# First self-attention of a decoder layer: engine loops replaced by a written-out order of tile steps

## What was changed

The loops over tiles and pairs go. Every step becomes a function of the tile t (and the pair g) that does nothing where that tile does not exist, and each engine's queue is one written list of steps, unrolled over n, in which each step has its own distance to n. The arithmetic, the tiles and their buffers stay; waits on semaphores that the new order needs are added, and their values are constants. quantise_q is cut in four steps (add_q_bias, scale_q, round_q, repeat_q). The other steps that the lists call (score, transpose_p, weigh, maximum and so on) keep their instructions. The diff, without their changed heads:

```diff
-        Q_TRANSPOSED_AT = (5,6)
-        def tiles(eng, body):
-
-
-            body(0, 0)
-            with eng.Fori(0, TILES // 2 - 1) as i:
-                body(2 * i + 1, 1)
-                body(2 * i + 2, 0)
-            body(TILES - 1, 1)
-
-        def is_last(t):
-            return isinstance(t, int) and t == TILES - 1
-
-        def is_first(t):
-            return isinstance(t, int) and t == 0
-
-        def pair(t, par, g):
-
-            if g >= HG and is_last(t):
-                return None
-            return (t + g // HG if g // HG else t), (par + g // HG) % 2, g % HG, t * HG + g
+        def exists(t):
+            return 0 <= t < TILES
...
             load_columns(0)
-            load_rows(0, 0)
+            load_rows(0)
             load_columns(1)
-            load_rows(1, 1)
             load_columns(2)
-            with sp.Fori(0, TILES // 2 - 2) as i:
-                for par in range(2):
-                    load_columns(2 * i + (3 + par))
-                    store(2 * i + par)
-                    load_rows(2 * i + (2 + par), par)
-            load_columns(TILES - 1)
-            for par in range(2):
-                store(TILES - 4 + par)
-                load_rows(TILES - 2 + par, par)
-            for t in (TILES - 2, TILES - 1):
-                store(t)
+            load_columns(3)
+            load_columns(4)
+            load_rows(1)
+            for n in range(TILES):
+                load_columns(n + 5)
+                store(n)
+                load_rows(n + 2)
...
-            def body(t, par, half, splits=True):
-
-                if splits:
-                    split(t + 2)
-                add_bias(par, half)
-                if not is_first(t):
-                    inverse_deviation(t - 1)
-
-            split(0)
-            split(1)
-            body(0, 0, 0)
-            with pool.Fori(0, TILES // 2 - 2) as i:
-                body(2 * i + 1, 1, i)
-                body(2 * i + 2, 0, i + 1)
-            for t in range(TILES - 3, TILES):
-                body(t, t % 2, t // 2, t + 2 < TILES)
-            inverse_deviation(TILES - 1)
+            for n in range(TILES + 4):
+                add_bias(n - 3)
+                split(n)
+                inverse_deviation(n - 4)
...
-            def body(t, par):
-                for g in range(HG):
-                    v = t * HG + g
-                    ahead = pair(t, par, g + 2)
-                    if ahead:
-                        score(*ahead)
-                    if not is_first(t) and g == 3:
-                        transpose_o(t - 1)
-                    if g == Q_TRANSPOSED_AT[0] and not is_last(t):
-                        transpose_q(t + 1, 0)
-                    for i in range(2):
-                        if g in (0, 1) and not is_last(t):
-                            project(t + 1, (2 * g + i,))
-                        if g in (4, 5) and not is_first(t):
-                            project_out(t - 1, (2 * (g - 4) + i,))
-                        if i == 0:
-                            transpose_p(g, v)
-                            if g >= 2:
-                                weigh(t, g - 2, v - 2)
-                            elif not is_first(t):
-                                weigh(t - 1, HG - 2 + g, v - 2)
-                    if g == Q_TRANSPOSED_AT[1] and not is_last(t):
-                        transpose_q(t + 1, 1)
-
             pe.wait_ge(ident_ready, 9)
-            project(0, (0, 1, 2, 3))
-            transpose_q(0, 0)
-            transpose_q(0, 1)
-            score(0, 0, 0, 0)
-            score(0, 0, 1, 1)
-            tiles(pe, body)
-            for g in (HG - 2, HG - 1):
-                weigh(TILES - 1, g, (TILES - 1) * HG + g)
-            transpose_o(TILES - 1)
-            project_out(TILES - 1, (0, 1, 2, 3))
+            for n in range(TILES + 4):
+                transpose_p(n - 4, 6)
+                score(n - 3, 2)
+                transpose_p(n - 4, 7)
+                project(n - 1, (1,))
+                score(n - 3, 3)
+                weigh(n - 4, 5)
+                transpose_p(n - 3, 0)
+                weigh(n - 4, 6)
+                weigh(n - 4, 7)
+                transpose_p(n - 3, 1)
+                score(n - 3, 4)
+                transpose_o(n - 4)
+                score(n - 3, 5)
+                project(n - 1, (2,))
+                transpose_p(n - 3, 2)
+                weigh(n - 3, 0)
+                score(n - 3, 6)
+                transpose_p(n - 3, 3)
+                weigh(n - 3, 1)
+                project_out(n - 4, (0,))
+                transpose_q(n - 2, 0)
+                score(n - 3, 7)
+                project(n - 1, (3,))
+                weigh(n - 3, 2)
+                weigh(n - 3, 3)
+                project_out(n - 4, (1,))
+                transpose_p(n - 3, 4)
+                project_out(n - 4, (2,))
+                score(n - 2, 0)
+                transpose_p(n - 3, 5)
+                transpose_q(n - 2, 1)
+                score(n - 2, 1)
+                project(n, (0,))
+                project_out(n - 4, (3,))
+                weigh(n - 3, 4)
...
-            def exponentials(par, g, v):
+            def exponentials(t, g):
+                if not exists(t):
+                    return
+                par, v = t % 2, t * HG + g
+                if g == 0:
+                    wait(act, rden_ready, t - 1)
                 act.wait_ge(nmax_ready, v + 1)
...
-            def body(t, par):
-                for g in range(HG):
-                    ahead = pair(t, par, g + 1)
-                    if ahead:
-                        exponentials(*ahead[1:])
-                    if g or not is_first(t):
-                        copy_p((g - 1) % HG, t * HG + g - 1)
-                    if g == 3 and not is_first(t):
-                        copy_o(t - 1)
-                    for i in range(2):
-                        if g == Q_TRANSPOSED_AT[i] and not is_last(t):
-                            copy_q(t + 1, 1 - par, i)
-
             act.wait_ge(ident_ready, 9)
-            for i in range(2):
-                copy_q(0, 0, i)
-            exponentials(0, 0, 0)
-            tiles(act, body)
-            copy_p(HG - 1, TILES * HG - 1)
-            copy_o(TILES - 1)
+            for n in range(TILES + 2):
+                exponentials(n - 1, 1)
+                copy_p(n - 2, 6)
+                copy_p(n - 2, 7)
+                copy_q(n - 1, 1)
+                exponentials(n - 1, 2)
+                exponentials(n - 1, 3)
+                copy_p(n - 1, 0)
+                copy_o(n - 2)
+                copy_p(n - 1, 1)
+                exponentials(n - 1, 4)
+                copy_p(n - 1, 2)
+                exponentials(n - 1, 5)
+                copy_p(n - 1, 3)
+                copy_q(n, 0)
+                exponentials(n - 1, 6)
+                exponentials(n - 1, 7)
+                copy_p(n - 1, 4)
+                copy_p(n - 1, 5)
+                exponentials(n, 0)
...
-            def quantise_q(t, par, part):
-
-                if part == 0:
-                    head.at(t)
-                    dve.wait_ge(q_proj, t + 1)
-                    nc.vector.tensor_tensor(q_f[:, :], qp_ps[:, :], bq[:, :], ALU.add).then_inc(q_read, 1)
-                    dve.wait_ge(q_read, t + 1)
-                    head(nc.vector.tensor_reduce(q_am[:, :], q3, axis=AX.X, op=ALU.max, apply_absolute_value=True))
-                if part == 1:
-                    head.settle()
-                    head(nc.vector.tensor_scalar(q_t[:, :], q_am[:, :], SCALE / 127.0, 1e-8, ALU.mult, ALU.max))
-                    head.settle()
-                    head(nc.vector.tensor_scalar(q_s[par][:, :], q_t[:, :], 1.0, None, ALU.mult))
-                    head(nc.vector.reciprocal(q_r[:, :], q_t[:, :]))
-                    head.settle()
-                    head(nc.vector.tensor_scalar(q_r[:, :], q_r[:, :], SCALE, None, ALU.mult))
-                if part == 2:
-                    head.settle()
-                    head(nc.vector.tensor_tensor(q3, q3, q_r[:, :].unsqueeze(2).to_broadcast([P, HEADS1, HD1]), ALU.mult))
-                    head.settle()
-                    head(nc.vector.tensor_scalar(q_f[:, :], q_f[:, :], MAGIC, MAGIC, ALU.add, ALU.subtract))
-                    head.settle()
-                    wait(dve, qT_done, 2 * t)
-                    head(nc.vector.tensor_scalar(q_rep[:, :, 0, :], q3, 127.0, -127.0, ALU.min, ALU.max))
-                    head.settle()
-
-                    nc.vector.tensor_copy(q_rep[:, :, 1:3, :],
-                                          q_rep[:, :, 0:1, :].to_broadcast([P, HEADS1, 2, HD1])).then_inc(q_int, 1)
...
-            def add_residual(t, par):
+            def add_residual(t):
+                if not exists(t):
+                    return
+                par = t % 2
                 dve.wait_ge(x_added, t + 1)
                 wait(dve, y_out, 16 * t)
                 dve.wait_ge(out_proj, t + 1)
...
```

(279 more changed lines are left out.)

## The program it belongs to

```python
q = (x @ Wq + bq).reshape(1, B * N, H, hd)          # 2048 tokens, 16 heads of 32
kv = (cond @ Wkv + bkv).reshape(1, -1, 2, H, hd)    # 256 keys
...
q = _fq_sym(q, axis=-1)
k = _fq_sym(k, axis=-1)
v = _fq_sym(v, axis=2)
attn = jnp.einsum('bhqd,bhkd->bhqk', q, k)
attn = jax.nn.softmax(attn.astype(jnp.float32), axis=-1)
attn = _fq_unsigned(attn, axis=-1)
out = jnp.einsum('bhqk,bhkd->bhqd', attn, v)
out = jnp.transpose(out, (0, 2, 1, 3)).reshape(B, N, C)
return out @ Wp + bp
...
x = _layernorm(x + _L0_attn_ref(...), axis=-1)
```

## Where the time went without the edit

| | |
|---|---|
| time, median of 3 runs | 2911.97 us (2911.82 to 2914.41) |
| the profiled execution: time, span | 2914.78 us, 2913.0 us |
| instructions in the span | 45886 |
| busy over the span: PE, DVE, ACT, POOL | 86%, 66%, 54%, 36% |
| stretch 140 to 200 us: PE, DVE, ACT busy | 45.46, 47.21, 43.50 us |
| stretch 420 to 460 us: PE, DVE, ACT busy | 9.64, 20.17, 13.31 us |

### One profiled run, no edit

The page is one execution under the profiler, slowest core; times in us unless marked ns, Lnnn a source line. Parts: engine busy times, 40 slices in busy tenths (PEclk is TensorE's granted clock), DMA queues, the critical chain, the costliest instruction groups (busy, mean ns, idle before and its releaser), DMA issues. The chain is left out here.

```text
span 2913.0 us, 45886 instructions
## 1 busy us (share of the span) xinstructions
PE 2501.0 (86%) x15656; PEld 2108.3 (72%) x15672; DVE 1918.8 (66%) x3277; ACT 1561.1 (54%) x3866; POOL 1045.3 (36%) x1085
## 2 busy tenths in 40 slices
PE   4777761059999999999999969995899989999998
PEld 3455541059999998888888858874799868888886
DVE  4787868857878787777776659875799841222222
ACT  1777756637777777666666654321577721211211
POOL 1222213135666666555555530142244311111111
PEclk7778875579999999999999989996999999999999
DMA  2010105674444343434333115443132041223112
GB/s 94 26 32 32 43 27 197 217 253 134 131 126 136 122 138 111 132 103 131 106 104 102 59 43 167 118 113 106 58 103 75 16 136 58 102 80 107 58 58 87
DMA packets 205305, 294.36 MB, mean 101 GB/s; under 512 B 45264, under 2 KB 136016, under 8 KB 196816
## 3 DMA queue, kind: packets, MB, share of 16 engines
q1 hardware_dynamic: 205104, 291.77, 30.9%
HBM read 228.68 MB, written 63.05 MB: 100 GB/s over the span
## 5 line engine op out<-in xcount | busy, mean ns | idle before, releaser
L1214 PE MATMUL at_pq_ps<-pw_w_hi,at_xq 128*128 128x512 f32 x512 | 214.9, 420 | 64.2 <-DMA at_xq<-xs 55.3
L2515 POOL TENSOR_TENSOR s_a_r<-s_a_f,s_a_r 128x512 fp32r<-128x512 f32 x64 | 82.7, 1292 | 458.8 <-ACT s_a_r L2594 458.8
L1383 ACT ACTIVATE at_e<-at_s_ps,at_nmax 128x256 f32<-128x256 f32 x512 | 237.2, 490 | 1.2 <-DVE at_nmax L1550 1.2
L2677 DVE TENSOR_TENSOR s_a_f<-s_g_s,s_u_ps 128x512 f32<-128x512 f32 x64 | 44.0, 687 | 286.2 <-PE s_u_ps L2546 262.7
L1393 ACT CAST at_pT_hi<-at_pT_ps 128x1024 fp32r<-128x1024 f32 x128 | 130.5, 1019 | 183.2 <-PE at_pT_ps L1297 183.2
L1443 POOL TENSOR_TENSOR at_q_rs<-at_q_var,at_half 128x4 f32<-128x4 f32 x128 | 128.7, 1006 | 251.3 <-DVE at_q_var L1506 251.3
L1550 DVE TENSOR_REDUCE at_nmax<-at_s_ps 128x4 f32<-128x1024 f32 x128 | 156.8, 1225 | 88.5 <-PE at_s_ps L1280 82.9
L1214 PE MATMUL at_pq_ps<-pw_w_lo,at_xq 128*128 128x512 f32 x512 | 204.9, 400 | 0.0
L1450 POOL TENSOR_TENSOR at_k_rs<-at_k_var,at_half 128x2 f32<-128x2 f32 x128 | 145.9, 1140 | 158.5 <-DVE at_k_var L1513 158.4
L2535 PE MATMUL s_g_ps<-ff_xT,s_w 128*128 128x512 f32 x768 | 192.0, 399 | 9.5 <-DVE s_w L2605 9.5
L2546 PE MATMUL s_u_ps<-ff_xT,s_w 128*128 128x512 f32 x768 | 189.1, 395 | 0.0
(11 more groups left out here) (290 smaller groups left out, 7805.1 us busy)
## 6 DMA issues: line engine op xcount, KB each, us to landing
at_xkv<-xs SPq DMA_DIRECT2D x64, 1024.0 KB, 5.0
at_xq<-xs SPq DMA_DIRECT2D x64, 512.0 KB, 3.8
ff_xT<-xnT SPq DMA_DIRECT2D x32, 1024.0 KB, 6.5
xs<-qi_xo SPq DMA_DIRECT2D x32, 512.0 KB, 4.2
cat<-at_cat SPq DMA_DIRECT2D x128, 128.0 KB, 1.8
s_yb<-cat SPq DMA_DIRECT2D x64, 256.0 KB, 2.9
s_raw<-in_wproj SPq DMA_DIRECT2D x32, 256.0 KB, 3.2
xnT<-s_xT SPq DMA_DIRECT2D x16, 512.0 KB, 3.3
```

The lines of the kernel that those rows point to most:

```text
L1214: last = nc.tensor.matmul(pq_ps[j][:, :], xq[d % NX][:, k, tok], w[:, par, k, 0:QC], start=(k == 0 and y == 0), stop=(k == KB - 1 and y == 1))
L1383: last = nc.scalar.activation(e[u][:, i, :], s_ps[:, i, :], ACT.Exp, bias=nmax[u][:, i:i + 1], accum_out=den[u][:, i:i + 1])
```

## Expected

The prediction took the first self-attention to be bound by the order in its queues, engines waiting in turn for one another. From 2912 us it took 40 for fifteen steady tiles and added 5 at the start: 2877 us, range 2846 to 2913.

## On the chip

Run time stayed within half a per cent, up by 0.21%.

| | before | with the change |
|---|---|---|
| median (range, runs) | 2912.62 us (2908.65 to 2920.99, 20) | 2919.93 us (2913.2 to 2924.19, 20) |
| ratio to before, 95% interval | | 1.0021 (1.0014 to 1.0029) |
| span of the profiled execution | 2913.0 us | 2915.4 us |
| first and last normalisation of a tile in stage 1 | 114.5, 430.4 us | 115.4, 430.6 us |

What follows compares the result with a forecast made beforehand.

Steps and rivals of the forecast that it cites:

- which queues can set the pace: First self-attention: bound by queue order, VectorE, TensorE and ScalarE waiting in turn for one another; no engine full.
- 2.7 us saved on each of fifteen tiles: Steady part of the first self-attention: 19.5 us a tile, 2.7 us less; fifteen tiles give 40 us.
- the 5 us at the start: Start of stage 1: first scores behind the second tile's projection, a GpSimd split and part of a projection; 5 us once.
- The slower way that it named: Stage 1: residual addition ahead of next maximum awaits late output projection; 1 us a tile longer, 2932 us; slower 0.13.
- The waits that the prediction wanted shortened: First self-attention, in 230 us: VectorE 38.9 us for scores, ScalarE 31.8 for scaled maxima, TensorE 41.1 for rounded probabilities.
- 2 us of idle time in a tile of 19.5 us: VectorE, first self-attention: about 2 us of its 4.7 us idle time per tile remains, with only two score tiles.
- VectorE's work at 17.5 us a tile: First self-attention: VectorE busiest, 181.46 us of 230, 17.5 us a tile; the change removes no engine's work.

## Afterwards

### Why the prediction was wrong

**Main cause.** The prediction was 2877 us, 35 us faster; the change measured 2919.93 us, 0.2% slower than before. The new order closed a loop over all engines that brings one tile a turn. GpSimd adds the bias to a row tile (a tile of x for the residual addition) before it splits the next tile of x for the projection to q, the load of that row stands in SyncE's list behind the store of a finished tile, that store needs the tile's normalisation, and the normalisation comes after the output projection, which on TensorE stands behind the projection that needs the split. Each turn took 24.1 us, where a tile took 22.2 us before. The kernel before also loaded the row behind the store, but its GpSimd list had the split ahead of the bias addition. Opened at either of two places, by one swap of two lines, the changed kernel took 2838.56 us (row load ahead of the store) and 2838.59 us (split ahead of the bias addition). Opened here means that the loop stays, but by an estimate from its rows then allows a tile in 11 or 12 us, less than the 17.1 us that a tile took. So the loop cost about 81 us (2919.93 - 2838.56), a little more than the 75 us by which the new order with the row load moved is faster than before (2913.69 us for the kernel before in the same comparison, ratio 0.9748, 0.9731 to 0.9765).

**The step that failed: which queues can set the pace.** The prediction took the middle of the stage to be bound by VectorE, TensorE and ScalarE waiting for one another, and summed 2.7 us saved on each of fifteen tiles, 19.5 us a tile instead of 22.2 us. GpSimd's split and a load are in its sum once, in the 5 us at the start; what their queues cost in the steady part it put at nothing, without a reason. In place of 19.5 us a tile took 24.1 us. GpSimd's busy share, 50.05 of 230 us before, is no such reason: with the change GpSimd is busy even less, 44.22 us, and its queue sets the pace, since it waited 108.2 us in that stretch for row tiles with the split behind it. The split's own wait in the same list is 0.8 us. Here the split has no wait and the bias addition in front of it has all of it, so the order of the queue is what delays the split, as the swap of the two showed. The Trainium skill's page "TensorE: Matmul & The Clock Gate", section "Architectural detail: the array is 16× 32×32, not 1× 128×128", says that ScalarE's and VectorE's queues are strictly first in, first out and GpSimd's is so for each of its cores; the rows for GpSimd agree, the bias addition beginning at 219.36 us after 11.99 us of waiting and the split at 220.70 us.

**The slower way that it named.** It named the residual addition standing ahead of the next maximum while it waits for a late output projection, and priced it at 1 us a tile. That wait is there, 75.2 us in ten tiles, 7.5 us each. But it is the loop's echo on VectorE, not a cause: with the row load moved, and VectorE's list as it was, the residual addition waited only once for the projection in the whole execution, 4.1 us. That a tile got slower by 24.1 - 22.2 = 1.9 us, near the price of 1 us, is luck: the wait that was named is the right one, but what makes it is not on VectorE.

**What was right, and too small.** The waits that the prediction wanted shortened were shortened: VectorE's for scores from 38.9 to 4.7 us and ScalarE's for maxima from 31.8 to 1.8 us in 230 us, and TensorE's for rounded probabilities went from 41.1 us to nothing that its matmuls show. The prediction allowed VectorE 2 us of idle time in a tile of 19.5 us. With the loop open a tile took 17.1 us, VectorE and ScalarE both 94% busy (169.29 and 169.19 of 180 us). The forecast of 2.7 us saved a tile would have been 5.1 us. The prediction also held VectorE's work at 17.5 us a tile, more than the whole of such a tile. It is less in the new order: 149.54 us in 230 us at 24.1 us a tile are 15.7 us, and 169.29 us in 180 us at 17.1 us a tile are 16.1 us. The same instructions got shorter, the rounding of probabilities 418 ns in the mean (426 ns with the row load moved) where it took 505 ns; why is not shown.

**The term for the start.** 5 us were counted for the second tile's projection ahead of the first scores; the rows named for it show the split, but no projection. The first scores began at 65.4 us, and at 66.1 us before, so this term was nothing.

**Why the total hardly moved.** The store of the first tile came 0.8 us later than before (115.99 against 115.20 us), that of the twelfth 25 us later (383.69 against 358.74 us), and the last one level again (431.14 against 430.95 us). So the turns of the loop lost those 24 us, and the last four tiles gave them back: behind the last split the loop no longer binds, and they took 47.5 us where they took 72.2 us before. How much of that comes from work that was done ahead before the loop closed, such as a first residual addition at 102.0 us instead of 111.6 us, the runs do not part.

**The form of the code.** Before's order with its hardware loops written out took 2912.46 us, 0.9995 (0.9985 to 1.0005) of before's time. The missing branches explain nothing of the result beyond this interval.

### What to carry to other kernels

When steps are reordered, follow one tile through all queues, the idle ones and the one that issues DMAs too, and look for a way from a tile's last step back to a next tile's first: each such loop, divided by the tiles between its ends, is a lower bound on the time of a tile. A load that only needs a free buffer should not be issued behind a store that needs a finished result, and a producer for the bottleneck should not stand behind an instruction that waits for such a load; here mending either of the two was enough. In a trace, a long wait once a tile on every engine, with no engine full, was the sign of such a loop.

### What the runs showed of the hardware

With the row load issued ahead of the store, which opened the loop, GpSimd's bias addition meets VectorE's scaling and rounding of q, and instructions of both engines take longer. The timeline has:

```profile
192.38 0.68 DVE L646 TENSOR_TENSOR s_q_f<-s_q_f,s_q_r 128x512 f32<-128x512 f32 x1
192.41 1.77 POOL L405 TENSOR_TENSOR s_xrow<-s_xrow,s_bp 128x512 f32<-128x512 f32 x1
193.09 1.38 DVE L648 TENSOR_SCALAR s_q_f<-s_q_f 128x512 f32<-128x512 f32 x1
```

The rounding (L648) takes 1.38 us beside the bias addition where it takes 0.427 us in the changed kernel without it, and the bias addition 1.77 us where 1.26 us. The Trainium skill's page "SBUF — State Buffer", section "Who interferes with whom", says that such VectorE instructions and GpSimd share a pair of ports that one of them holds for a whole instruction. The rows agree in kind: the rounding ends at 194.47 us, 0.3 us behind the bias addition (194.18 us). In the mean from 150 to 330 us the scaling (L646) and the rounding (L648) took, with the row load moved:

```profile
L646 DVE TENSOR_TENSOR s_q_f<-s_q_f,s_q_r 128x512 f32<-128x512 f32 x10 | 11.7, 1166 | 0.0
L648 DVE TENSOR_SCALAR s_q_f<-s_q_f 128x512 f32<-128x512 f32 x10 | 9.0, 901 | 0.3
```

and with the split moved ahead of the bias addition instead, where the bias addition waits for its row and comes at another time:

```profile
L646 DVE TENSOR_TENSOR s_q_f<-s_q_f,s_q_r 128x512 f32<-128x512 f32 x10 | 6.8, 682 | 0.0
L648 DVE TENSOR_SCALAR s_q_f<-s_q_f 128x512 f32<-128x512 f32 x10 | 4.3, 427 | 0.3
```

So the second swap parts the two, and VectorE is busy 164.95 us of 180 us instead of 169.29 us. The kernel takes the same time all the same, 2838.59 against 2838.56 us; ScalarE is busy 170.37 and 169.19 us of the 180 us. Other waits differ between the two runs as well, so that the meeting costs nothing at all is not shown, only that parting it brought nothing here.

After TensorE's wait of 6.18 us the 512-column matmuls took 0.63 us for a while (199.99 to 201.69 us), and 0.39 us again from 203.67 us on. The granted clock was 0.50, the level of 1.2 GHz, from 199.4 to 202.1 us, behind that wait, and 1.00, the level of 2.4 GHz, from 203.6 to 210 us. In the mean it was 0.85 in the middle stretch (150 to 380 us) with the loop closed and 0.89 with it open (150 to 330 us).
